# Values of four heads made in one 512-column product, kept in a ring of ten key-block slots

### What does this kernel compute?

```python
def block(x, W_K, W_Q, W_V, W_O, w1, w2, w3):   # x: (4, 1024, 256); W_K, W_Q, W_V: (16, 128, 256)
    n = layernorm(x)
    k, q, v = (einsum('ihd,bpd->biph', W, n) for W in (W_K, W_Q, W_V))
    scores = einsum('biph,biqh->biqp', k, q)     # causal mask, divided by sqrt(128)
    z = einsum('biqp,biph->biqh', softmax(masked(scores)), v)
    x = x + einsum('df,bqf->bqd', W_O, flatten_heads(z))          # W_O: (256, 2048)
    n = layernorm(x)                             # w1, w2: (704, 256), w3: (256, 704), quantised to -1, 0, 1
    return x + (sigmoid(n @ quant(w1).T) * (n @ quant(w2).T)) @ quant(w3).T
```

### Which lines change?

V units of the groups in the middle are made for four heads (two groups) at once, one key block to a unit, in matmuls of 512 columns (`VV`). The first groups and half of the last keep the old form. A `VV` set c covers half of the key blocks of groups c+2 and c+3, so that the sets overlap by a group. The values lie in ten slots of one key block by four heads instead of two buffers of eight key blocks by two heads, and the weights of two groups lie side by side. In each stage both V units come ahead of the first QK unit and the output units last; the lists of ScalarE and VectorE follow. The order in which weights of V and O are brought in changes, and from stage 6 GpSimd splits weights and quantises ahead of its work on the turned probabilities.

```diff
 PE_HEAD = [
     ("S", 0, 0), ("S", 0, 1), ("AV", -2, 0), ("AV", -2, 1), ("S", 0, 2), ("S", 0, 3), ("AV", -2, 2), ("AV", -2, 3), ("V", 0, 0),
-    ("QK", 1, 0), ("QK", 1, 1), ("O", -2, 0), ("QK", 1, 2), ("O", -2, 1), ("V", 0, 1),
+    ("V", 0, 1), ("QK", 1, 0), ("QK", 1, 1), ("QK", 1, 2), ("O", -2, 0), ("O", -2, 1),
 ]
 ACT_HEAD = [
-    ("S", 0, 0), ("S", 0, 1), ("W", 0, 4), ("W", 0, 5), ("S", 0, 2), ("S", 0, 3), ("AE", -2, 0), ("V", 0, 0), ("QK", 1, 0),
-    ("PH", -1, 0), ("QK", 1, 1), ("PH", -1, 1), ("PH", -1, 2), ("QK", 1, 2), ("V", 0, 1), ("PH", -1, 3),
+    ("S", 0, 0), ("S", 0, 1), ("W", 0, 4), ("W", 0, 5), ("S", 0, 2), ("S", 0, 3), ("AE", -2, 0), ("V", 0, 0), ("V", 0, 1),
+    ("PH", -1, 0), ("QK", 1, 0), ("PH", -1, 1), ("QK", 1, 1), ("PH", -1, 2), ("QK", 1, 2), ("PH", -1, 3),
 ]
 DVE_HEAD = [
-    ("S", 0, 0), ("V", -1, 1), ("S", 0, 1), ("TR", 0, 0), ("TR", 0, 1), ("S", 0, 2), ("S", 0, 3), ("TR", 0, 2), ("TR", 0, 3),
-    ("AE", -2, 0), ("V", 0, 0), ("R", 0, 0), ("QK", 1, 0), ("QK", 1, 1), ("O", -2, 0), ("QK", 1, 2), ("O", -2, 1),
+    ("S", 0, 0), ("O", -3, 1), ("S", 0, 1), ("TR", 0, 0), ("TR", 0, 1), ("S", 0, 2), ("S", 0, 3), ("TR", 0, 2), ("TR", 0, 3),
+    ("AE", -2, 0), ("V", 0, 0), ("V", 0, 1), ("R", 0, 0), ("QK", 1, 0), ("QK", 1, 1), ("QK", 1, 2), ("O", -2, 0),
 ]
...
+WIDE = NG - 3
+V_SLOTS = 10
+SPLIT_FIRST = 6
+SLOT_ORDER = (4, 5, 0, 1, 2, 3, 6, 7, 8, 9)
+
 def v_step(t, i):
-    return ((t + 1) // HG, i) if t % HG else (t // HG, HG + i)
+    if t < 3:
+        return ("V", 1, HG * (t - 1) + i)
+    if t == 3:
+        return ("V", 2, HG + i)
+    if t < 4 + 2 * WIDE:
+        return ("VV", (t - 4) // 2, HG * (t % 2) + i)
+    return ("V", NG - 1, HG + i)
...
+def v_last_reader(kind, c, u):
+    if kind == "VV":
+        return 2 * c + 1 + 2 * (u // 2)
+    return 2 * WIDE + 1 if c == NG - 1 else None
 
 def w_step(t, i):
-    if t % HG == 0:
-        return ("qk_0", t // HG + 1) if i == 0 else ("o", t // HG)
-    return ("qk_1", (t + 1) // HG) if i == 0 else ("v", (t + 3) // HG)
+    if i == 0:
+        return (f"qk_{t % HG}", (t + 1) // HG if t % HG else t // HG + 1)
+    if t < 5:
+        return [("o", 0), ("v", 2), ("o", 1), ("v", 3), ("o", 2)][t]
+    if t == LAST - 1:
+        return "o", NG - 1
+    return ("v", t // HG + 1) if t % HG == 0 else ("o", (t - 1) // HG if t > 5 else NG)
...
-QUANT_SLOT = {4 + FF_FROM + n: (n // 3, n % 3) for n in range(9)}
+QUANT_SLOT = {5 + FF_FROM + n: (n // 3, n % 3) for n in range(9)}
...
-        w_v = {(k, n): sb(f"w_v_{k}_{n}", [P, DT, GW], f32r) for k in range(2) for n in HL}
+        w_v = {n: sb(f"w_v_{n}", [P, DT, 2 * GW], f32r) for n in HL}
...
-        v = {(b, n): sb(f"v_{b}_{n}", [P, KB, GW], f32r) for b in range(2) for n in HL}
+        v = {n: sb(f"v_{n}", [P, V_SLOTS, 2 * GW], f32r) for n in HL}
...
-        lastT = {n: v[0, n][:, :, :].rearrange("p a b -> p (a b)").rearrange("p (n q) -> p n q", q=Q) for n in HL}
+        lastT = {n: xT[n][:, :, :].rearrange("p a b -> p (a b)").rearrange("p (n q) -> p n q", q=Q) for n in HL}
...
             for t in range(H):
+                if t >= SPLIT_FIRST:
+                    for i in range(2 * (t < LAST)):
+                        if w_step(t, i) in W_AT:
+                            split(w_step(t, i))
+                    if t in QUANT_SLOT:
+                        quantise(*QUANT_SLOT[t])
                 for n in range(QT * (t > 0)):
                     turned_lo(t - 1, n)
...
-                if t < LAST:
+                if t < SPLIT_FIRST:
                     for i in range(2):
                         if w_step(t, i) in W_AT:
                             split(w_step(t, i))
...
-                if t in QUANT_SLOT:
-                    quantise(*QUANT_SLOT[t])
...
+                elif kind == "VV":
+                    kb = KB // 2 * (h % 2) + i
+                    pj_free(pe, kind, h, i)
+                    if i == 0:
+                        pe.wait_ge(w_split, W_AT["v", h + 3] + 1)
+                    product(pj_bank(kind, h, i)[:, :],
+                            [(lambda n, t=t: xT[n][:, t, kb * P:(kb + 1) * P], lambda n, t=t: w_v[n][:, t, :])
+                             for t in range(DT)]).then_inc(pj_done, 1)
...
-    nc = bacc.Bacc("TRN2", target_bir_lowering=False, num_devices=1)
+    nc = bacc.Bacc("TRN2", target_bir_lowering=False, num_devices=1, dynamic_dma_scratch_size=8192)
```

More of the change, by code:

```diff
@@ L138, in tile_of, with v_maker, v_slot @@
     return n if h == BY_HALF else QT - 1 - n
+WIDE = NG - 3
+V_SLOTS = 10
+SPLIT_FIRST = 6
+SLOT_ORDER = (4, 5, 0, 1, 2, 3, 6, 7, 8, 9)
 def v_step(t, i):
-    return ((t + 1) // HG, i) if t % HG else (t // HG, HG + i)
-def w_step(t, i):
-    if t % HG == 0:
-        return ("qk_0", t // HG + 1) if i == 0 else ("o", t // HG)
-    return ("qk_1", (t + 1) // HG) if i == 0 else ("v", (t + 3) // HG)
+    if t < 3:
[5 more added lines that the diff above has]
+    return ("V", NG - 1, HG + i)
+def v_maker(pair, kb):
+    if pair < 2 or (pair == 2 and kb >= KB // 2) or (pair == NG - 1 and kb >= KB // 2):
+        return ("V", pair, kb // 2)
+    return ("VV", pair - 2 if (pair - 2) % 2 == kb // (KB // 2) else pair - 3, kb % (KB // 2))
+def v_slot(pair, kb):
+    kind, c, u = v_maker(pair, kb)
+    if kind == "VV":
+        return SLOT_ORDER[(KB // 2 * c + u) % V_SLOTS], pair % 2
+    if kb >= KB // 2 and pair in (0, NG - 1):
+        return 4 + (kb - KB // 2) // 2, kb % 2
+    return kb + (2 if kb >= KB // 2 else 0), pair % 2
+def v_last_reader(kind, c, u):
+    if kind == "VV":
+        return 2 * c + 1 + 2 * (u // 2)
+    return 2 * WIDE + 1 if c == NG - 1 else None
+def w_step(t, i):
+    if i == 0:
[5 more added lines that the diff above has]
+    return ("v", t // HG + 1) if t % HG == 0 else ("o", (t - 1) // HG if t > 5 else NG)
 def all_steps(before, head, after, extra):
@@ L157, in all_steps @@
         for kind, at, i in head:
+            if t + at < 0:
+                continue
             if kind == "V":
-                step = (kind, *v_step(t + at, i))
+                step = v_step(t + at, i)
             else:
@@ L189 @@
 DVE_STEPS = all_steps(DVE_BEFORE, DVE_HEAD, DVE_AFTER, LIMITS)
-PJ = [s for s in PE_STEPS if s[0] in ("V", "QK", "O", "T")]
+PJ = [s for s in PE_STEPS if s[0] in ("V", "VV", "QK", "O", "T")]
 PJ_AT = {s: n for n, s in enumerate(PJ)}
 AV_AT = {s: n for n, s in enumerate(s for s in PE_STEPS if s[0] == "AV")}
-HI_AT = {s: n for n, s in enumerate(s for s in ACT_STEPS if s[0] in ("V", "QK", "T"))}
+HI_AT = {s: n for n, s in enumerate(s for s in ACT_STEPS if s[0] in ("V", "VV", "QK", "T"))}
 Z_AT = {s: n for n, s in enumerate(s for s in ACT_STEPS if s[0] == "AE")}
-assert PJ == [s for s in DVE_STEPS if s[0] in ("V", "QK", "O", "T")]
-assert list(HI_AT) == [s for s in PJ if s[0] in ("V", "QK", "T")]
+assert PJ == [s for s in DVE_STEPS if s[0] in ("V", "VV", "QK", "O", "T")]
+assert list(HI_AT) == [s for s in PJ if s[0] in ("V", "VV", "QK", "T")]
 assert list(Z_AT) == [s for s in DVE_STEPS if s[0] == "AE"]
@@ L371, in flat4, with w_v_of, v_heads, v_made @@
             return t[:, :, :, :].rearrange("p a b c -> p (a b c)")
-        def w_raw(part):
-            return raw_o[:, :] if part == "o" else raw_qkv[:, {"qk_0": slice(0, QKW), "qk_1": slice(QKW, 2 * QKW),
-                                                              "v": slice(2 * QKW, 2 * QKW + VW)}[part]]
+        def w_v_of(n, g):
+            return w_v[n][:, :, g % 2 * GW:(g % 2 + 1) * GW]
+        def v_heads(n, h, kb):
+            slot, at = v_slot(h // HG, kb)
+            at = at * GW + h % HG * DH
+            return v[n][:, slot, at:at + DH]
+        def v_made(n, kind, c, u):
+            if kind == "VV":
+                slot = SLOT_ORDER[(KB // 2 * c + u) % V_SLOTS]
+                return v[n][:, slot, :].rearrange("p (a b) -> p a b", b=GW)
+            (slot, at), (other, _) = v_slot(c, 2 * u), v_slot(c, 2 * u + 1)
+            if slot == other:
+                return v[n][:, slot, :].rearrange("p (a b) -> p a b", b=GW)
+            return v[n][:, slot:slot + 2, at * GW:(at + 1) * GW]
+        def w_raw(part):
+            if part == "o":
+                return raw_o[:, :]
+            if part == "v":
+                return raw_qkv[:, 2 * QKW:2 * QKW + VW].rearrange("p (t c) -> p t c", t=DT)
+            return raw_qkv[:, 0:QKW] if part == "qk_0" else raw_qkv[:, QKW:2 * QKW]
         def w_place(part, g, n):
             if part == "v":
-                return flat(w_v[g % 2, n])
+                return w_v_of(n, g)
             if part == "o":
@@ L599, in _ @@
                         if part == "v" and g >= 2:
-                            pj_ready(act, pj_done, "V", g - 2, HG * 2 - 1)
+                            pj_ready(act, pj_done, "V" if g < 4 else "VV", g - 2 if g < 4 else g - 4, KB // 2 - 1)
                         if part == "o" and g >= 2:
@@ L614, in _ @@
                                   scale=-SCALE if i == 1 else 1.0).then_inc(pj_hi, 1)
```

(35 more changed lines are left out.)

### What did one profiled run look like?

The page is one execution under the profiler, slowest core; times in us unless marked ns, Lnnn a source line. Parts: engine busy times, 40 slices in busy tenths (PEclk is TensorE's granted clock), DMA queues, the critical chain, the costliest instruction groups (busy, mean ns, idle before and its releaser), DMA issues.

```text
span 286.4 us, 5266 instructions; the slowest of 8 cores (285.7 to 286.4 us)
## 1 busy us (share of the span) xinstructions
PE 280.3 (98%) x1770; PEld 254.5 (89%) x1770; DVE 217.1 (76%) x447; ACT 186.7 (65%) x363; POOL 186.3 (65%) x155
## 2 busy tenths in 40 slices
PE   7999999999999999999999999999999999999995
PEld 7878988888989898989989898989898999899995
DVE  5778798787868777787868787777868686576874
ACT  1558688677795956667667667676665756584452
POOL 3603869755738196987969696979798786481200
PEclk9999999999999999999999999999999999999999
DMA  7851666748666454545475353447352513300002
GB/s 175 220 165 38 165 136 172 173 107 227 136 183 163 127 129 108 133 103 132 116 192 166 82 143 105 119 126 196 105 129 71 128 45 95 92 2 1 0 2 73
DMA packets 19690, 34.23 MB, mean 120 GB/s; under 512 B 4624, under 2 KB 6672, under 8 KB 19664
## 3 DMA queue, kind: packets, MB, share of 16 engines
q1 hardware_dynamic: 19136, 32.79, 45.3%
q0 software_dynamic: 384, 0.98, 1.4%
q10 hardware_dynamic: 144, 0.13, 0.1%
HBM read 13.70 MB, written 0.52 MB: 50 GB/s over the span
## 4 chain that ended last, share of the span: by engine, by line
PE 85%; DVE 4%; SPq 4%; DMA 2%; ACT 2%; issue 2%; POOL 1%; DVEq 0%; POOLq 0%; ACTq 0%
PE pj L805 38%; PE scores L805 17%; PE z_bank L940 16%; PE scores L971 4%; SPq L432 4%; DMA arena<-probs 2%; PE pj L981 2%; PE z_bank L822 2%; PE pj L816 2%; PE scores L908 1%; PE z_bank L925 1%; DVE probs L749 1%; PE pj L893 1%; ACT k_hi L613 1%; PE scores L835 1%
## 5 line engine op out<-in xcount | busy, mean ns | idle before, releaser
L553 POOL TENSOR_TENSOR probsT_lo<-arena,probsT_hi 128x1024 fp32r<-128x1024 f32 (+3 forms) x60 | 92.4, 1574 | 51.6 <-ACT probsT_hi L646 51.6
L635 ACT ACTIVATE probs<-scores,neg_max 128x256 f32<-128x256 f32 (+3 forms) x60 | 47.8, 796 | 27.6 <-DVE neg_max L740 27.4
L740 DVE CUSTOM_DVE_ANT_0 scores<-scores,hidden_keys 128x256 f32<-128x256 f32 (+1 forms) x64 | 52.6, 824 | 13.2 <-PE scores L805 13.1
L749 DVE STREAM_TRANSPOSE probs<-probs 128x256 f32<-128x256 f32 (+3 forms) x60 | 50.4, 842 | 12.8 <-ACT probs L635 12.6
L646 ACT ACTIVATE probsT_hi<-arena 128x1024 fp32r<-128x1024 f32 (+3 forms) x60 | 42.4, 734 | 0.6 <-DMA arena<-probs 0.5
L621 ACT ACTIVATE v_hi<-pj 128x512 fp32r<-128x512 f32 x32 | 19.1, 598 | 28.7 <-PE pj L805 26.4
L805 PE MATMUL pj<-xT_hi,w_qk_hi 128*128 128x512 f32 x90 | 35.5, 394 | 0.1
L805 PE MATMUL pj<-xT_lo,w_qk_hi 128*128 128x512 f32 x90 | 35.3, 393 | 0.0
L940 PE MATMUL z_bank<-probsT_lo,v_hi 128*128 128x64 f32 (+3 forms) x112 | 35.2, 315 | 0.0
L940 PE MATMUL z_bank<-probsT_hi,v_lo 128*128 128x64 f32 (+3 forms) x112 | 35.2, 314 | 0.0
L805 PE MATMUL scores<-k_hi,q_hi 128*128 128x512 f32 (+1 forms) x96 | 34.8, 362 | 0.4 <-ACT probs L635 0.3
(11 more groups left out here) (124 smaller groups left out, 702.2 us busy)
## 6 DMA issues: line engine op xcount, KB each, us to landing
arena<-probs SPq DMA_DIRECT2D x228, 80.0 KB, 2.1
raw_qkv<-wqkv SPq DMA_DIRECT2D x24, 256.0 KB, 3.5
raw_ff<-w SPq DMA_DIRECT2D x3, 704.0 KB, 6.8
raw_o<-wo SPq DMA_DIRECT2D x8, 256.0 KB, 3.6
raw_ff<-w SPq DMA_DIRECT2D x2, 640.0 KB, 5.8
arena<-xk SPq DMA_DIRECT2D x4, 256.0 KB, 4.5
arena<-probs POOLq DMA_DIRECT2D x12, 80.0 KB, 2.8
stream<-xq SPq DMA_DIRECT2D x1, 512.0 KB, 5.6
```

The source lines that it names most:

```text
L553: gp.tensor_tensor(turned_probs("lo", r), cells_of(turned[h % 2], r), turned_probs("hi", r).bitcast(f32), ALU.subtract).then_inc(pl_done, 1)
L635: sc.activation(cells_of(probs[h % 2][:, :], i), by_cell(src), ACT.Exp, bias=neg_max[:, h, i:i + 1], scale=-1.0, accum_out=row).then_inc(s ...
L740: ve.tensor_tensor_reduce(out=tile, in0=tile, in1=hidden_keys[:, S - keys_of(i):], scale=1.0, scalar=LARGEST, op0=ALU.add, op1=ALU.min, ac ...
L749: ve.transpose(own, own).then_inc(tr_done, 1)
```

### What were the times without the change?

| | |
|---|---|
| time, median of 3 runs | 288.31 us (288.19 to 288.31) |
| profiled execution | 288.23 us, span 286.4 us |
| TensorE matmuls busy | 280.3 us, 98%, x1770 |
| TensorE weight loads busy | 254.5 us, 89% |
| VectorE busy | 217.1 us, 76% |
| ScalarE busy | 186.7 us, 65% |
| GpSimd busy | 186.3 us, 65% |
| granted TensorE clock, cores | 0.999 to 1.000 of full speed |

### What happened to the run time?

The kernel now needs 4.6% more time.

The changed kernel takes 301.73 us (median of 5 runs) against 288.31 us: a ratio of 1.0465, 95% interval 1.0449 to 1.0482, so 4.65% slower. The forecast was 287.2 us.

A forecast was written before the change was run, and what follows sets the result against it. TensorE was taken to bound the kernel, never pausing in these heads; 288.31 us less 0.9 to 1.2 us for twenty wider V units gave 287.2 us, range 286.5 to 288.2.

The forecast's parts named there:

- The price of the change is TensorE's own time, unless it makes a wait.: One core's head: TensorE busy for all 15.50 us, VectorE 11.94, ScalarE 10.45, GpSimd 13.02, so TensorE's time sets the price.
- the low part of the V weights: GpSimd's split in the same head: weights there at 140.73 even behind both 1.31 us splits, ahead of V's start at 141.11.
- the ring of banks: Three banks between TensorE's units and the engines draining them, with a fifth of their time free: hold five full units in a row.
- the copies: After the q unit: ScalarE 0.62 us per 512-column copy, VectorE 0.69 us per low part; TensorE has about 2.8 us of units left.
- The strongest counter case: GpSimd's V weight split late in four middle heads: TensorE stands about 0.6 us in each, 2.4 against 1.0 saved, 289.7 us.
- Half the matmuls thus save only about 0.045 us a unit: Twenty V units, twelve 256-column matmuls becoming six of 512: 1.42 us against QK's 1.39 and 1.36, saving 0.9 to 1.2 us.

### Why was the prediction wrong?

The forecast was 287.2 us, a gain of 0.9 to 1.2 us on TensorE; the kernel took 301.73 us. The main cause is the time of two loads. The change raised the stage numbers of the feed-forward quantising by one, which left GpSimd's order of it against the turned probabilities as it was but let SyncE issue the second and third weight loads one stage later, behind sixteen other transfers. GpSimd then stood 5.7 and 6.3 us for them with the low parts of the probabilities queued behind, and TensorE with it. By the span of the slowest of cores 0 to 3, on which the kernel before takes 286.7 us and the changed kernel 298.9 us (on another chip), the changed kernel with only the two loads issued a stage earlier took 287.6 us, and the kernel before with only these loads issued a stage later took 296.4 us.

- **"The price of the change is TensorE's own time, unless it makes a wait."** The clause was right, and the search for waits was incomplete. This is the step that failed: the forecast followed the low part of the V weights, the ring of banks and the copies, and did not mention the renumbered quantising, which put it at nothing without a reason. It never asked which transfer the quantising needs and which list issues it. What the runs showed in its place is GpSimd's wait of 5.7 and 6.3 us for two weight loads, worth 11.3 us in all. The strongest counter case, a late split of the V weights by GpSimd, was priced at 289.7 us and was the wrong wait: in the changed kernel such a split ended at 140.75 us and TensorE's first value unit started at 141.33, with no wait for it in the trace.
- **The price of a stall.** The counter case priced a wait at the idle time alone, 0.6 us in each of four heads. Behind the idle 3.0 and 4.0 us at the two stalls TensorE worked 6.1 us at a granted clock of 0.50 and 0.52, 1.2 instead of 2.4 GHz, which costs another 3.0 and 2.9 us. The Trainium skill, TensorE: Matmul & The Clock Gate, section "HAM oscillation — how this bites in real kernels", tells of a kernel whose waits for DMA make each next tile start at the lower clock; this trace agrees, at two places.
- **"Half the matmuls thus save only about 0.045 us a unit: twenty units, 0.9 us, perhaps 1.2 us if the unit costs 1.36."** Right, at the upper end: with the loads a stage earlier in both, the changed kernel took 1.15 us more when its value units were cut into 256-column matmuls again (288.75 against 287.6 us), and the starts give 0.055 us a unit.
- **"A ring of three banks ... should hold five full units in a row."** Right: the block of values, keys, queries and outputs of a stage took 8.26 us against 8.42, with no stop.
- **The order on VectorE.** The forecast asked whether the copies keep pace with the units, and not what VectorE does first in the next stage. An output unit of 0.87 us stands there now, between the maxima of the first two score tiles, in place of a 0.69 us low part; the second exponential ends too late for the bank of the fourth score tile, and the last two score units take 2.67 us instead of 2.43 in each stage. With the output unit put behind the second maximum, and the loads a stage earlier as before, the kernel took 284.9 us instead of 287.6. This alone is more than the wide matmuls save.

The account by the slowest of cores 0 to 3, from 286.7 us: wide matmuls -1.15, VectorE's order +2.7, a remainder of -0.65 that was not taken apart (the new order of TensorE's units among it), which gives 287.6; the late loads +11.3, which gives 298.9.

### What carries over to other kernels?

When a step is renumbered or moved in one engine's list, look up every list that reads the same number, and follow each step's inputs back to the queue that issues them: a transfer that goes out one stage late stalls everything behind its reader, if the reader stands ahead of urgent work in an in-order engine. Price a stall of a full TensorE with the slow clock behind it: here 3.0 us of idling cost 6.0 us, and 4.0 us cost 7.1. And when a unit is moved to the end of a stage, look at what its copy-out step now delays at the start of the next one.

### What did the runs show of the hardware that was not expected?

- Idling of 3.0 us in all was followed by 6.1 us at half clock (0.50), so the cost was 6 us. Shorter idling did it too, and not every time: in the kernel before with the loads a stage later, TensorE of core 0 idled 1.7 us between 160 and 172 us, and the granted clock was 0.76 from 166 to 172 and 0.96 in the next 6 us; at the second stall it idled 1.3 us between 214 and 220 us, and the clock stayed at 1.00 to 232 us. Cores of one die in one run differed there by up to 7 us (289.5 to 296.3, 290.7 to 297.6), with mean clocks of 1.000 to 0.983 and 0.994 to 0.983; in the second pair 3.5 us of it is TensorE's own waiting (2.9 against 6.4 us).
- A 512-column matmul starts every 0.23 us and a 256-column one every 0.12 us, so halving the count of matmuls at equal columns saved 4% of a value unit (1.43 to 1.375 us) and no more.
- On one chip the changed kernels were granted a lower clock than the kernel before (mostly 0.961 on cores 0 to 3, against 0.970 to 0.980) without idling. The kernel with the loads earlier and VectorE's steps swapped took 293.88 us there against 293.15 for the kernel before, where cores 0 to 3 on another chip had 284.9 against 286.7; at equal granted clock (0.959 to 0.961) it was 0.9 us ahead, 291.8 against 292.7. Why less clock was granted is open.
